# Two gates of a chunk by ScalarE and GpSimd, and a new order of the preparation, in a Mamba kernel on Trainium2

**Profiler page.** How to read it: one execution, slowest core, us unless ns; L and a number is a source line. 1 busy time by engine, 2 the same in 40 slices (tenths; PEclk the granted TensorE clock), 3 DMA queues, 4 the chain that set the end, 5 groups by cost and what they waited for, 6 DMA issues and landing times. The chain is left out here.

```text
span 8127.9 us, 75437 instructions
## 1 busy us (share of the span) xinstructions
PE 6462.5 (80%) x21028; PEld 2510.8 (31%) x21028; DVE 7823.9 (96%) x7411; ACT 5562.6 (68%) x9589; POOL 6978.7 (86%) x3444
## 2 busy tenths in 40 slices
PE   5778788887888878787888878888788787775888
PEld 2223232332323323232222323223232232222555
DVE  8999999999999999999999999999999999996777
ACT  5677776777767777677777777777776777763444
POOL 3899889988999898999899898998989998995555
PEclk8999999999899999999998989999898989977999
DMA  6454455545555455554545445454455545551110
GB/s 184 118 122 111 108 127 117 120 120 113 134 117 117 104 117 123 124 122 106 128 119 123 110 109 125 117 132 110 114 130 117 117 106 115 127 118 52 39 37 27
DMA packets 566028, 909.25 MB, mean 112 GB/s; under 512 B 58368, under 2 KB 200192, under 8 KB 564352
## 3 DMA queue, kind: packets, MB, share of 16 engines
q1 hardware_dynamic: 565632, 904.73, 46.7%
HBM read 715.55 MB, written 188.94 MB: 111 GB/s over the span
## 5 line engine op out<-in xcount | busy, mean ns | idle before, releaser
L905 POOL TENSOR_TENSOR hc<-h,crep 128x1024 f32<-128x1024 f32 x2048 | 4778.2, 2362 | 580.7 <-PE acc L474 438.1
L1033 DVE TENSOR_TENSOR_SCAN h<-dA,carry,bu 128x512 f32<-128x512 f32 x3072 | 3693.8, 1258 | 0.0
L629 ACT ACTIVATE dA<-drep,cur 128x512 f32<-128x512 f32 x4096 | 2619.1, 711 | 71.7 <-DMA drep<-delta_dram 69.4
L1018 DVE TENSOR_TENSOR bu<-durep,B_all 128x1024 f32<-128x1024 f32 x2048 | 2389.3, 1211 | 58.6 <-PE B_all L456 30.5
L456 PE MATMUL B_all<-dtc,spread_b 128*128 128x512 f32 x2048 | 1263.7, 702 | 1204.3 <-DVE bu L1018 1202.4
L474 PE MATMUL acc<-hc,gather 128*32 128x512 f32 x8192 | 1238.6, 679 | 5.8 <-POOL hc L905 5.8
L498 PE MATMUL work<-xT,inw 128*128 128x512 f32 x2048 | 1094.3, 684 | 135.0 <-ACT xT L649 124.3
L1033 DVE TENSOR_TENSOR_SCAN h<-dA,bu 128x512 f32<-128x512 f32 x1024 | 1169.7, 1199 | 0.1
L638 ACT COPY carry<-h 128x4 f32<-128x4 f32 x1023 | 199.5, 195 | 1252.1 <-DVE h L1033 1250.7
L508 PE MATMUL work<-xs,taps 128*128 128x512 f32 x2048 | 947.3, 605 | 0.0
L456 PEld LDWEIGHTS B_all<-dtc,spread_b 128*128 128x128 f32 x2048 | 364.1, 204 | 1838.3 <-DVE bu L1018 1717.6
(11 more groups left out here) (179 smaller groups left out, 6849.0 us busy)
## 6 DMA issues: line engine op xcount, KB each, us to landing
drep<-delta_dram SPq DMA_DIRECT2D x1024, 256.0 KB, 6.4
durep<-du_dram SPq DMA_DIRECT2D x1024, 256.0 KB, 7.3
crep<-c_dram SPq DMA_DIRECT2D x1024, 64.0 KB, 6.3
delta_dram<-za SPq DMA_DIRECT2D x64, 1024.0 KB, 4.2
du_dram<-relu SPq DMA_DIRECT2D x64, 1024.0 KB, 5.3
x_res<-xbuf SPq DMA_DIRECT2D x64, 512.0 KB, 3.8
xbuf<-x_res SPq DMA_DIRECT2D x64, 512.0 KB, 6.4
xc<-xbuf SPq DMA_DIRECT2D x63, 512.0 KB, 4.3
```

Source lines behind the costliest of these rows:

```text
L629: act.activation(dA[:, 4 * (s % 2) + k, :], drep[q % 2][:, k, :], ACT.Exp, scale=cur[:, p_, 4 * s + k:4 * s + k + 1]).then_inc(da_ready, 1)
L905: pool.tensor_tensor(hc[:, pair, :], h[:, pair, :], crep[:, j:j + 1, :].to_broadcast([P, 2, T]), ALU.mult).then_inc(hc_ready, 1)
L1018: dve.tensor_tensor(bu[:, 2 * k:2 * k + 2, :], durep[q % 2][:, 2 * k:2 * k + 2, :], B_all[:].unsqueeze(1).to_broadcast([P, 2, T]), ALU.mul ...
L1033: dve.tensor_tensor_scan(h[:, r, :], dA[:, r, :], bu[:, k, :], start, ALU.mult, ALU.add).then_inc(scanned, 1)
```

**Timings so far.**

| what | before |
|---|---|
| median of 3 runs | 8126.55 us (8124.68 to 8131.29) |
| profiled execution | 8129.7 us, span 8127.9 us |
| VectorE (DVE) busy | 7823.9 us, 96% of the span |
| GpSimd (POOL) busy | 6978.7 us, 86% |
| TensorE (PE) busy | 6462.5 us, 80% |
| ScalarE (ACT) busy | 5562.6 us, 68% |
| scans, 3072 + 1024 | 3693.8 + 1169.7 us |
| GpSimd's products with C, 2048 | 4778.2 us busy, 580.7 us idle before them |

**Computes.**

```python
xs, z = split(x @ in_w.T)                      # 512 + 512 channels
xc = silu(cb + causal_conv4(xs, conv_w))
dt, Bm, Cm = split(xc @ xp_w.T, [16, 32])
delta = softplus(dt @ dt_w.T + dt_b)
for t in range(L):                             # for each channel and each of 16 states
    h = h * exp(delta[t] * A) + delta[t] * xc[t] * Bm[t]
    y[t] = sum_over_states(h * Cm[t])
y = (y + xc * D_skip) * silu(z)
x = layer_norm(y @ out_w.T + x)
```

**Patch.** Where the gates run, and the order of the preparation.

The gates of quarters 1 and 3 (the second and the fourth) leave VectorE: ScalarE copies acc from PSUM into the SBUF tile sums, which frees acc, and GpSimd multiplies that copy by silu(z). The skip product moves from the first step of a quarter to its second. GpSimd computes delta and du in a first quarter and the other three, each stored on its own; its two affine products of the layer norm move to steps 0 and 2 of the following turn; silu of xc moves a step ahead. Convolution, z projection, transposes and their copies move one step ahead, and the table of work-buffer fills is built by a loop. The diff, cut:

```diff
+    SKIP_AT = (1, 1, 1, 1)
...
@@ sync
             def load_x(n):
-                    sp.wait_ge(summed, 2 * (NG * (n - 2) + QS) + 1)
+                    sp.wait_ge(summed, 2 * (NG * (n - 2) + QS + 1) + 1)
...
+            def store_part(dst, src, part, done):
+                quarters = slice(0, 1) if part == 0 else slice(1, DB)
+                sp.dma_start(dst.rearrange("(e p) t -> p e t", p=P)[:, quarters], src[:, quarters]).then_inc(done[part], 16)
...
-                    store_delta(n, p_)
-                    store_du(n, p_)
+                    store_delta(n, p_, 0)
+                    store_du(n, p_, 0)
                     load_delta(n, p_, 0)
                     load_du(n, p_, 0)
+                    store_delta(n, p_, 1)
                     load_c(n, p_, 0)
+                    store_du(n, p_, 1)
                     load_c(n, p_, 1)
                     load_delta(n, p_, 1)
                     load_c(n, p_, 2)
@@ tensor
             def skip_term(n, p_, q):
                 if q == 0:
                     pe.wait_ge(skip_w, 16 * layer_of(n) + 16)
-                if positive(DB * n + q):
-                    pe.wait_ge(acc_read, DB * n + q)
-                pe.matmul(acc[:], skip[:, q, :], xc[:, p_, q, :], start=True, stop=False, skip_group_check=True)
+                pe.matmul(acc[:], skip[:, q, :], xc[:, p_, q, :], start=False, stop=False, skip_group_check=True)
...
-                if s % QS == 0:
-                    skip_term(n, p_, s // QS)
+                q = s // QS
+                if s % QS == 0 and positive(DB * n + q):
+                    pe.wait_ge(acc_read, DB * n + q)
+                if s % QS == SKIP_AT[q]:
+                    skip_term(n, p_, q)
...
             def project_out(m, p_, j):
                 if j == 0:
+                    pe.wait_ge(gated, 2 * (m + 1))
...
-                        if s in (8, 9):
+                        if s in (7, 8):
...
-                            if s == 10:
+                            if s == 9:
                                 transpose_x(g + 2)
...
-                            if s in (13, 14, 15):
-                                convolve(g + 2, s - 13)
+                            if s >= 12:
+                                convolve(g + 2, s - 12)
@@ scalar
+            def take_sums(n, q):
+                act.wait_ge(summed, 2 * (NG * n + QS * (q + 1)))
+                if positive(2 * n + q // 2):
+                    act.wait_ge(gated, 2 * n + q // 2)
+                squares_ahead = n if q == 1 else min(n, TOT - 1)
+                if positive(squares_ahead):
+                    act.wait_ge(squared, squares_ahead)
+                act.copy(sums[:, 0, :], acc[:]).then_inc(acc_read, 1)
...
                 for s in range(NG):
                     keep_states(group(g, s - 1))
+                    if s == 10 and not is_last(g) and g < TOT - 2:
+                        copy_xT(g + 2)
+                    if s == 2 and not is_first(g):
+                        take_sums(g - 1, DB - 1)
+                    if s == 10:
+                        take_sums(g, 1)
                     exp(group(g, s + 1), here if s + 1 < NG else other)
                     if not is_last(g):
                         if s == 0:
-                            copy_conv(n, other, 2)
+                            copy_conv(n, other, 3)
                             take_params(n, other)
-                        if s == 1:
-                            copy_conv(n, other, 3)
                             tanh_xc(n, other)
-                    if s == 1:
+                    if s == 0:
                         silu_z(g, here)
@@ gpsimd
+            def gate(n, p_, q):
+                if q == 1:
+                    pool.wait_ge(z_done, n + 1)
+                pool.wait_ge(acc_read, DB * n + q + 1)
+                pool.tensor_tensor(sz[:, p_, q, :], sums[:, 0, :], sz[:, p_, q, :], ALU.mult).then_inc(gated, 1)
...
+            def delta(n, part):
+                e = rows(part)
+                pool.wait_ge(log_ready, n + 1)
+                pool.tensor_tensor(za[:, e], quad[:, e], relu[:, e], ALU.add).then_inc(delta_ready, 1)
+
+            def delta_u(n, p_, part):
+                e = rows(part)
+                pool.wait_ge(xc_ready, n + 1)
+                pool.wait_ge(delta_ready, 2 * n + part + 1)
+                pool.tensor_tensor(relu[:, e], za[:, e], xc[:, p_, e], ALU.mult).then_inc(du_ready, 1)
...
             def turn(g, ph):
                 for s in range(NG):
-                    if not is_last(g):
-                        if s == 2:
-                            silu_xc(g + 1, other)
-                        if s == 7:
-                            softplus(g + 1, other, 0)
+                    if s == 1 and not is_last(g):
+                        silu_xc(g + 1, other)
                     times_c(group(g, s))
+                    if g >= 2:
+                        if s == 0:
+                            affine(g - 2, 0)
+                        if s == 2:
+                            affine(g - 2, 1)
                     if not is_first(g):
+                        if s == 3:
+                            gate(g - 1, other, DB - 1)
                         if s == 8:
                             mean(g - 1)
                         if s == 10:
                             variance(g - 1)
-                        if s == 12:
+                        if s == 13:
                             newton_step(g - 1)
+                    if s == 10:
+                        gate(g, here, 1)
                     if not is_last(g):
-                        if s == 8:
-                            softplus(g + 1, other, 1)
-                        if s in (10, 11):
-                            softplus(g + 1, other, s - 8)
-                    if not is_first(g):
-                        if s == 15:
-                            affine(g - 1, 0)
-                            affine(g - 1, 1)
+                        if s in (7, 8):
+                            softplus(g + 1, other, s - 7)
+                        if s == 9:
+                            delta(g + 1, 0)
+                            delta_u(g + 1, other, 0)
+                        if s == 11:
+                            delta(g + 1, 1)
+                        if s == 13:
+                            delta_u(g + 1, other, 1)

             turns(pool, turn)
+            gate(TOT - 1, 1, DB - 1)
+            for k in range(2):
+                affine(TOT - 2, k)
@@ vector
                     scan(at, ph, 0)
-                    if s == 2 and not is_first(g):
-                        gate(g - 1, other, DB - 1)
-                    if s in (6, 10, 14):
+                    if s in (6, 14):
                         gate(g, here, (s - 6) // 4)
...
-            m = TOT - 1
-            gate(m, 1, DB - 1)
```

More of the change, by code:

```diff
@@ L69, in mamba_layers @@
     C_DB, C_CB = 0, DB
+    SKIP_AT = (1, 1, 1, 1)
+    FILL_BANK = {"xp": 0, "dt0": 1, "dt1": 0, "dt2": 1, "dt3": 0, "out0": 0, "out1": 1, "tr0": 0, "tr1": 1}
+    FILL_BANK.update({f"{name}{e}": e % 2 for name in ("z", "xs", "c") for e in range(4)})
     xv = xbuf.rearrange("(c t p) d -> c p t d", t=NT, p=P)
@@ L145, in mamba_layers @@
         in_w, mid_w, skip_w, post_w = sem("in_w"), sem("mid_w"), sem("skip_w"), sem("post_w")
-        c_stored, delta_stored, du_stored = sem("c_stored"), sem("delta_stored"), sem("du_stored")
+        c_stored = sem("c_stored")
+        delta_stored = [sem("delta_stored_first"), sem("delta_stored_rest")]
+        du_stored = [sem("du_stored_first"), sem("du_stored_rest")]
         c_loaded = [sem(f"c_loaded{j}") for j in range(QS)]
@@ L158, in mamba_layers @@
             sem(n) for n in ("da_ready", "bb_ready", "bu_ready", "scanned", "hc_ready", "summed", "carried"))
-        acc_read, row_summed, mean_ready, squared, var_ready, lnv_done, guess_ready, newton, root_done, normed, weighted, x_ready = (
-            sem(n) for n in ("acc_read", "row_summed", "mean_ready", "squared", "var_ready", "lnv_done", "guess_ready", "newton",
+        acc_read, gated, row_summed, mean_ready, squared, var_ready, lnv_done, guess_ready, newton, root_done, normed, weighted, x_ready = (
+            sem(n) for n in ("acc_read", "gated", "row_summed", "mean_ready", "squared", "var_ready", "lnv_done", "guess_ready", "newton",
                              "root_done", "normed", "weighted", "x_ready"))
@@ L190, in is_last @@
             return isinstance(g, int) and g == TOT - 1
[L192 to L212, removed]
-        def fill(b, n, name):
[L216 to L220, removed]
@@ L222, in mamba_layers, with place, place_head @@
-        LAST_OUT = (fill0(TOT, "out") + 1, fill1(TOT, "out") + 1)
+        fill_at, filled = {}, [0, 0]
+        def place(n, *names):
+            for name in names:
+                b = FILL_BANK[name]
+                fill_at[b, n, name] = filled[b]
+                filled[b] += 1
+        def place_head(n):
```

(98 more changed lines are left out.)

21 lines of the change are left out of this document (10 added, 11 removed).

**Outcome.** The kernel now needs 1.5% less time.

| | before | after |
|---|---|---|
| median | 8128.34 us (8124.68 to 8131.29, 4 runs) | 8008.66 us (8004.89 to 8011.15, 4 runs) |
| ratio | 1 | 0.9853, 95% interval 0.9836 to 0.987 |
| span of the profiled execution | 8127.9 us | 8006.6 us |
| VectorE busy | 7823.9 us | 7742.1 us |
| GpSimd busy | 6978.7 us | 7148.9 us |

The kernel is faster, and by more than the range of the prediction allowed (8028 to 8078 us).

What follows compares the result with a forecast made beforehand. The prediction took VectorE as the bound: 8126.6 us, less 74 us for gates taken off it, plus 4 us at the tail, gave 8056 us, with nothing counted for waits. It predicted 8055 us, range 8028 to 8078.

Steps and rivals of the forecast that it cites:

- What bounds the kernel: Over the 64 chunks VectorE was taken to set the pace, busy 5756.96 of 5800 us, about 113.5 us a chunk.
- The price of a gate: Two of four gates leave VectorE in each of 64 chunks: 128 x 0.58 = 74 us saved.
- The waits: VectorE's waits for B_all: moving the skip product may remove some of 27.4 us; at most 30 us, likeliest nothing.
- Lies beside it: ScalarE's copies (0.57 us) and GpSimd's products (1.2 us) stay off VectorE's path; GpSimd keeps about 6.7 us a chunk.
- the more even spread: GpSimd's 4.5 us products in steps 7 to 12 become two whole ones and pieces, so its lag should not grow.
- The danger that was named: Later affine products or GpSimd's smaller reserve delay B_all 2 us a chunk: 128 us back, 8184 us; slower given 0.06.
- The tail: At the end the last gate passes two engines and the previous chunk's weights come after it: about 4 us more, once.

**Why the time fell more than forecast.**

**Main cause.** VectorE sets the pace, and it lost two things: 0.60 us for each of the gates taken from it, 76 us until the last scan, and most of its waits, 58.7 us down to 13.6 us ahead of scans and products with B (7.1 of the 13.6 are at the kernel's start). Its last scan of the Mamba layers ends 126 us sooner (7394.4 to 7268.3 us). The two terms make 121 of them; 5 us are not assigned. On the chip the new order with all gates left on VectorE took 8074.45 us, 54 us less than before, and moving the two gates on top of that gave the other 66 us, to 8008.66 us. The moved gates gain nothing without the new order: with the same two gates moved in the old order the kernel took 8187.85 us, 60 us more than before.

**What bounds the kernel: right.** The forecast read VectorE as the bound from 5756.96 busy us in 5800, and after the change it is busy 5793.67 of 5800.

**The price of a gate: right.** The forecast took it from the distance to the next scan, 0.58 us, and not from the 0.67 us of its row; the distance between gates gives 0.60. The 74 us that were forecast are 76.

**The waits: this is the step that failed.** The forecast saw 43.0 us of idle time ahead of the products with B in its window, allowed at most 30 us for its going, by the move of the skip product, and without giving a reason put nothing of it into the likeliest sum. Spread over all chunks it is 0.8 us each; in the trace it is 3.3 us in one chunk of four, the first of each sequence, whose scans are 0.25 us a step faster, and each wait had a chain behind it that the new order cuts: a copy of x behind a root guess, a projection behind a late silu product, du behind two whole products. Two of these chains were cured one after the other in the kernel before. With ScalarE's copies of x ahead of the root guess, the waits for B_all (30.5 us over the whole span) went; with GpSimd's silu product a step sooner as well, so did those at step 3 (14.4 us); the kernel took 8120.37 and 8112.47 us, no less, because in the second its waits for du rose from 13.5 to 28.2 us and those ahead of scans from 0.1 to 12.6 us. With all of the order and the gates left on VectorE, its waits ahead of the products with B fell from 58.6 to 7.2 us. In the changed kernel VectorE's waits fell by 45 us (58.7 to 13.6); put into the sum, this term alone brings 8056 us to about 8011 us, against 8008.66 measured.

**"Lies beside it": right for the kernel as changed, wrong as an argument.** The forecast reckoned that GpSimd keeps 6.7 us a chunk, so its two products cost nothing. In the changed kernel it keeps 5.7 us (5503.13 busy us of 5800, in 52 chunks). With the gates moved in the old order it kept more, 8.8 us (5351.85 of 5800, in 50.7 chunks), and VectorE waited 98 us more ahead of its products with B than before. With the changed kernel's delta and du made whole again, at an almost equal sum of GpSimd's work, it took 8134.44 us, with 62 us of waits for du and 61 us for GpSimd's products. Free time per chunk said nothing of whether a product ends before the step that needs it. The forecast named the more even spread only as a reason why the lag should not grow; without it all of the gain was gone.

**The danger that was named: real, and met elsewhere.** It was late sums and B_all at 2 us a chunk, 8184 us, through a fuller GpSimd or later affine products. The kernel with the gates moved in the old order took 8187.85 us, and that this is near 8184 is chance: 62.9 us of its waits were for du, which the forecast hadn't named. With delta and du split in that kernel too it took 8285.24 us. The affine products' delay alone costs nothing that VectorE shows: with the whole new order and all gates on VectorE its only wait for inputs of scans and products was 7.2 us at the kernel's start. The three waits of 0.8 to 1.8 us in the changed kernel appear only with the gates moved as well; by which chain wasn't tried.

**The tail: right.** From the last scan to the first instruction of the feed-forward block passed 41.7 us before and 46.0 us after, 4.3 us more against a forecast of 4. It needs both reasons that the forecast gave, the last gate's way over two engines and the affine products of the chunk before behind it: with the affine products delayed and all gates on VectorE 41.1 us passed, and with the gates moved and the affine products in their old place 42.1 us.

**What stays open.** Of the order's parts only the split of delta and du, ScalarE's copies ahead of the root guess and the sooner silu product were tried. That tanh and silu a step earlier are needed for the copy of acc in step 2 is read from TensorE's 84.8 us of waits for that copy in the old order, and wasn't isolated; nor was the new place of the skip product. That the waits fall in the first chunk of a sequence because its scans are faster, and that in the old order the split delays the variance and through it the copies of x, is read from timelines.

**What to carry to other kernels.**

Before an instruction is given to an engine with room, follow what stands behind it there in program order and when the bounding engine needs that: work of 2.4 us a chunk, well inside 10.3 us of free time, cost 60 us in one order and gave 66 in another. Ask where in the period a small mean wait sits before leaving it out of a sum; here it was the first chunk of each sequence, one in four. A removed wait pays only down to the next deadline, so changes that cure the same chunk are tried together: a cure of 33 us gave 8 us alone, and the split was worth 126 us in one surrounding and cost 97 us in another.

**What the runs showed of the hardware.**

A wait of TensorE can cost more than its length, when its clock is low behind it. Windows of the kernel before (length, busy us of PE, PEld, DVE, ACT and POOL, granted clock, DMA share, GB/s): the projection behind a wait of 3.10 us, and the same eight rows in another chunk, there behind a wait of 2.41 us.

```profile
3393.90:3400.20 6.30, 6.29 (x9) 2.72 (x10) 5.13 (x5) 3.15 (x7) 6.30 (x3) 0.56 0.34 129
3053.10:3056.70 3.60, 3.56 (x9) 1.67 (x10) 3.60 (x5) 3.23 (x7) 3.60 (x2) 1.00 0.00 0
```

The granted clock was 0.56 in the first, so mostly the lower of the two levels, 1.2 GHz, and 1.00, 2.4 GHz, in the second, and the same work took 6.39 against 3.67 us: 2.7 us more, which is more than the 2.17 us that VectorE then waited. The length of that one wait doesn't decide it: of the 61 projections behind a wait for the copy of x in the kernel before, 8 took 3.67 us and 53 took 5.09 to 6.70 us; waits of 2.40 to 2.45 us stood ahead of both 3.67 and 5.37 us, and a wait of 0.58 us ahead of 6.14 us. With gates 2 and 4 moved and delta and du split, in the old order, it took 6.13 us behind a wait of 5.75 us, and with ScalarE's copies ahead of the root guess, so without the wait, 3.70 us. The Trainium skill, TensorE: Matmul & The Clock Gate, section "HAM oscillation — how this bites in real kernels", describes matmul groups that run at the low clock after each wait for data; the traces here agree for most of these waits, 53 of 61, and not for each.

The Trainium skill, Trainium Kernel Development and Optimization, section "Key Constraints", says that GpSimd can't access PSUM. No run here shows that; wherever GpSimd has a gate here it reads ScalarE's copy, and in the changed kernel that copy took 0.58 us and the product 1.27 us, against 0.60 us of VectorE's pace.

The mean of a row can move while the pace doesn't: with the new order and all gates on VectorE the scans with a carried state are listed at 1274 ns, and in the kernel before at 1258, yet its gates stand 28.39 us apart (3016.90 to 3045.29), as before. Distances between starts, not means, say what a busy engine spends.
